# Product stage of a graph kernel: the filter stays in PSUM until its product, and VectorE's row steps follow the product

### What does this kernel compute?

```python
bf = jnp.exp(coeff * (dist[:, None] - centers[None, :]) ** 2)
bf = ssp(bf @ W1 + b1)                      # ssp(x) = softplus(x) - log 2
bf = ssp(bf @ W2 + b2)                      # the filter
cut = jnp.where(dist < R_MAX, 0.5 * (jnp.cos(jnp.pi * dist / R_MAX) + 1.0), 0.0)
msg = h[src] * edge_feat * bf * cut[:, None]
agg = jax.ops.segment_prod(msg, dst, num_segments=n_nodes)
out = ssp(agg @ W3 + b3)
```

### What was edited?

The larger-of writes its result back into the PSUM half instead of into `a2`; the attributes are multiplied in there too, and the product reads its filter from PSUM. So PE may write a half again only after the product (`s_v`), not after the larger-of (`s_g4`), while ACT may reuse an `a2` buffer after the larger-of; `a2` has two buffers instead of three. VectorE makes larger-of, attributes and product of the next pair in a row, and then all eight row steps of the present one. The attribute load has a third piece where the last partition has fewer edges in a pair than the others (one pair in all), and the wait counts its pieces.

```diff
--- before.py
+++ after.py
@@ -1057,7 +1057,7 @@
             U = 4
             Q = 4
             R = 2
-            V = 3
+            V = 2
             C8 = 2 * C4
             hgat = sbt("hgat", [P, U, C8, D])
             prod_e = sbt("prod_e", [P, R, C8, D])
@@ -1091,6 +1091,8 @@
             wt_row = wt_d.rearrange("(a b) -> a b", a=1)
             run_rows = run_d[0:EP, :].rearrange("(p k) d -> p k d", k=EPP)
             stored_in = lambda r: 16 * len(range(r, PAIRS, U))
+            whole_ef = lambda f: (f + 1) * C8 <= KL
+            ef_done = lambda f: 16 * sum(2 + (i * C8 < KL and not whole_ef(i)) for i in range(f % Q, f + 1, Q))
 
             with nc.Block() as block:
                 @block.sync
@@ -1111,13 +1113,16 @@
 
                     def load_ef(f):
                         if f < PAIRS:
-                            n = width(f)
-                            of_pairs, top = (ef_whole, P) if f < KL // C8 else (ef_most, P - 1)
+                            n = width(f) // P
                             if f >= Q:
                                 sp.wait_ge(s_fin, f - Q + 1)
-                            for p0, p1 in ((0, 112), (112, top)):
-                                sp.dma_start(ef4[p0:p1, f % Q, 0:n].rearrange("p (c d) -> p c d", d=D),
-                                             of_pairs[p0:p1, f * C8:f * C8 + n // P, :]).then_inc(s_ei[f % Q], 16)
+                            cuts = [(0, 112, n), (112, P if whole_ef(f) else P - 1, n)]
+                            if f * C8 < KL and not whole_ef(f):
+                                cuts.append((P - 1, P, KL - f * C8))
+                            for p0, p1, m in cuts:
+                                rows_of = ef_most if p1 < P else ef_whole
+                                sp.dma_start(ef4[p0:p1, f % Q].rearrange("p (c d) -> p c d", d=D)[:, 0:m],
+                                             rows_of[p0:p1, f * C8:f * C8 + m, :]).then_inc(s_ei[f % Q], 16)
 
                     for r in range(Q):
                         load_dist(r)
@@ -1192,7 +1197,7 @@
                             n = width(f)
                             act.wait_ge(s_z24, f + 1)
                             if f >= V:
-                                act.wait_ge(s_v, f - V + 1)
+                                act.wait_ge(s_g4, f - V + 1)
                             nc.scalar.activation(a2[:, f % V, 0:n], ps2[f % 2][:, 0:n], ACT.Relu, bias=soft_max[:],
                                                  scale=-1.0).then_inc(s_r2, 1)
 
@@ -1238,7 +1243,7 @@
                         pe.wait_ge(s_l14, f.value(1, 1))
                         pe.wait_ge(s_x14, f.value(1, 1))
                         if f.reg is not None or f.const >= 2:
-                            pe.wait_ge(s_g4, f.value(1, -1))
+                            pe.wait_ge(s_v, f.value(1, -1))
                         z = ps2[f.parity()]
                         for a in range(0, n, BLK):
                             nc.tensor.matmul(z[:, a:a + BLK], one_b[:], c2_b[:], start=True, stop=False)
@@ -1280,19 +1285,17 @@
 
                     def larger(f):
                         if f < PAIRS:
-                            n = width(f)
-                            l = a2[:, f % V, 0:n]
+                            z = ps2[f % 2][:, 0:width(f)]
                             dve.wait_ge(s_l24, f + 1)
-                            nc.vector.scalar_tensor_tensor(l, ps2[f % 2][:, 0:n], -LN2, l, ALU.add, ALU.max
+                            nc.vector.scalar_tensor_tensor(z, z, -LN2, a2[:, f % V, 0:width(f)], ALU.add, ALU.max
                                                            ).then_inc(s_g4, 1)
 
                     def times_ef(f):
                         if f < PAIRS:
-                            n = width(f)
-                            l = a2[:, f % V, 0:n]
+                            z = ps2[f % 2][:, 0:width(f)]
                             dve.wait_ge(s_g4, f + 1)
-                            dve.wait_ge(s_ei[f % Q], 32 * (f // Q + 1))
-                            nc.vector.tensor_tensor(l, l, ef4[:, f % Q, 0:n], ALU.mult).then_inc(s_fin, 1)
+                            dve.wait_ge(s_ei[f % Q], ef_done(f))
+                            nc.vector.tensor_tensor(z, z, ef4[:, f % Q, 0:width(f)], ALU.mult).then_inc(s_fin, 1)
 
                     def products(f):
                         if f < PAIRS:
@@ -1302,7 +1305,7 @@
                             if f >= R:
                                 dve.wait_ge(s_run, 2 * (f - R) + 2)
                             nc.vector.tensor_tensor(prod_e[:, f % R, 0:n], hgat[:, f % U, 0:n],
-                                                    a2[:, f % V, 0:n * D].rearrange("p (c d) -> p c d", d=D), ALU.mult
+                                                    ps2[f % 2][:, 0:n * D].rearrange("p (c d) -> p c d", d=D), ALU.mult
                                                     ).then_inc(s_v, 1)
 
                     def run_on(b):
@@ -1341,9 +1344,9 @@
                     products(0)
                     for f in range(PAIRS):
                         larger(f + 1)
-                        run_on(2 * f)
                         times_ef(f + 1)
                         products(f + 1)
+                        run_on(2 * f)
                         run_on(2 * f + 1)
                     last = rows_e[:, (PAIRS - 1) % U, width(PAIRS - 1) // P - 1, :]
                     dve.wait_ge(s_run, NB)
```

### What does the profiler show before the change?

One profiled execution on the slowest core, in us unless ns is written; L12 is line 12 of the kernel. 1 busy time (PEld: TensorE's weight loads), 2 busy tenths in 40 slices (PEclk: granted clock), 3 DMA queues, 4 the chain that ended last, 5 costly groups with the idle time before them and its releaser, 6 DMA issues. The chain is left out here.

```text
span 4528.5 us, 61171 instructions
## 1 busy us (share of the span) xinstructions
PE 3408.6 (75%) x21477; PEld 2777.7 (61%) x21477; DVE 3296.5 (73%) x5077; ACT 2868.4 (63%) x3071; POOL 1931.8 (43%) x1883
## 2 busy tenths in 40 slices
PE   5888889789999999984666666666666666666642
PEld 4777777578878878873555555555555555555532
DVE  9999999645555554553777777777777777777774
ACT  3666666434444444435787787787777777777853
POOL 6222000411101111215666666666666666666633
PEclk7888888899999999996877777777778777778775
DMA  4444434679989989974666666666666666666631
GB/s 139 130 131 133 129 126 132 227 252 302 304 284 303 303 288 306 321 236 138 179 182 175 180 179 177 182 178 176 184 176 178 183 176 179 182 176 179 180 103 56
DMA packets 363338, 876.54 MB, mean 194 GB/s; under 512 B 54729, under 2 KB 213694, under 8 KB 363173
## 3 DMA queue, kind: packets, MB, share of 16 engines
q1 hardware_dynamic: 272469, 739.79, 50.7%
q0 software_dynamic: 59936, 119.71, 13.8%
q10 hardware_dynamic: 30768, 15.26, 1.1%
HBM read 653.46 MB, written 221.09 MB: 193 GB/s over the span
## 5 line engine op out<-in xcount | busy, mean ns | idle before, releaser
L1139 POOL DMA_INDIRECT hgat<-x_rows,edge_src x1564 | 1481.4, 947 | 833.4 <-issue 435.4
L864 PE MATMUL psum<-wide,hp 128*128 128x490 f32 x4704 | 1104.9, 396 | 54.7 <-DVE hp L952 31.7
L864 PEld LDWEIGHTS psum<-wide,hp 128*128 128x128 f32 x4704 | 890.5, 190 | 250.2 <-DVE hp L952 34.4
L800 ACT CAST wide<-gran 128x1470 fp32r<-128x1470 bf16 x336 | 478.0, 1423 | 612.2 <-PE psum L864 605.1
L1244 PE MATMUL psum<-c_b,one_b 96*128 96x512 bf16 x391 | 213.2, 545 | 762.2 <-ACT a L1188 761.2
L947 DVE CAST wide<-gran 128x1960 fp32r<-128x1960 bf16 x336 | 446.8, 1331 | 446.7 <-PE psum L864 431.9
L609 PEld LDWEIGHTS psum<-hi_hot,lo_hot 128*128 128x128 bf16 x7840 | 544.9, 155 | 219.1 <-issue 73.3
L1322 DVE TENSOR_SCALAR psum<-rows_e,edge_same,edge_first 128x128 f32<-128x128 f32 x1564 | 644.6, 412 | 42.5
L1248 PEld LDWEIGHTS psum<-v_sb,excess 128*128 128x128 f32 x3128 | 628.9, 280 | 36.8
L525 ACT CAST stage<-psum 128x490 bf16<-128x490 f32 x784 | 451.8, 576 | 308.7 <-PE psum L609 297.7
L609 PE MATMUL psum<-hi_hot,lo_hot 128*128 128x49 bf16 x7840 | 573.1, 219 | 95.6 <-DVE hi_hot L401 94.1
(11 more groups left out here) (220 smaller groups left out, 3644.5 us busy)
## 6 DMA issues: line engine op xcount, KB each, us to landing
gran<-step_counts SPq DMA_DIRECT2D x336, 857.5 KB
dist<-weight_by_step SPq DMA_DIRECT2D x195, 512.0 KB
running_products<-rows_e SPq DMA_DIRECT2D x195, 512.0 KB
step_counts<-stage SPq DMA_DIRECT2D x112, 857.5 KB
ef<-in_edge_attr SPq DMA_DIRECT2D x195, 448.0 KB
hgat<-x_rows,edge_src POOLq DMA_INDIRECT x1564
kn<-keep_and_norm_of_steps SPq DMA_DIRECT2D x48, 490.0 KB
ef<-in_edge_attr SPq DMA_DIRECT2D x171, 64.0 KB
```

The source lines that it names most:

```text
L800: nc.scalar.copy(wide[:, i % WIDE, :, NEARC:SB], gran[:, i % RING, :, NEARC:SB]).then_inc(s_wf, 1)
L864: last = nc.tensor.matmul(y, hps[:, 7 * g + i, part, :], wide[:, r, :, i * IS:(i + 1) * IS], start=first, stop=last_)
L1139: pool.indirect_dma_start(out=hgat[:, f % U, c, :], out_offset=None, in_=x1_d, in_offset=bass.IndirectOffsetOnAxis(ap=edge_src[:, 2 * f + ...
```

### How fast was the old version?

| | us |
|---|---|
| median of 3 runs | 4639.37 |
| lowest, highest | 4533.64, 5200.62 |
| the profiled execution's own time | 4530.54 |
| its span | 4528.5 |

### Did it help?

The kernel now needs 16.6% more time.

| | before | after |
|---|---|---|
| median, us | 4588.04 (10 runs, 4530.56 to 5200.62) | 5286.53 (10 runs, 5255.12 to 5293.51) |
| the profiled execution's own time, us | 4530.54 | 5294.89 |
| its span, us | 4528.5 | 5293.0 |

The changed kernel takes 1.1657 times as long (95% interval 1.1631 to 1.1682). This ratio leaves out the disturbed executions, which the medians hold, so it goes with the 4530.56 to 4536.72 us of the kernel before's five fastest runs rather than with 4588. The profiled executions are 764.5 us apart in their spans.

The account below looks back on a forecast made before the run. A two-pair loop through product, gathers, ReLU and larger-of was the bound: 11.73 to 10.3 us a pair, 196 pairs saving 275 us from about 4,535, giving 4,260; with 30 allowed, 4,290 us, 8 in 10 between 4,200 and 4,590.

Parts of the forecast that it names:

- PE isn't what ACT waits for: Product stage, ACT's second ReLU: second layer's matmuls ruled out, since PE had gone on at 2916.83, ReLU began at 2919.72.
- The ReLU hangs on GpSimd's last gather: Product stage: ACT's second ReLU follows GpSimd's last gather (2917.09, 0.95 long) by 1.7 us.
- the unnamed wait: Product stage: ACT idle 2.5 us a pair before its second ReLU, with no releaser in the profile.
- The release comes 1.7 us after the last gather: Product stage: gathers until 2918.04, ReLU at 2919.72; this delay was kept in the forecast loop.
- the loop of two pairs: Product, gathers, ReLU, larger-of, product: 23.47 us; with the product 2.9 us sooner, 20.6 us, 10.3 a pair.
- GpSimd's 10.0 us a pair fit below a period of 10.3: Product stage: GpSimd's eight gathers at 1.25 us (10.0) fit below the forecast 10.3 us a pair.
- The product frees the PSUM half early enough: Filter held in PSUM costs nothing: the freeing product ended at 2908.06, the next second layer began at 2910.2.
- operands in PSUM cost under 0.1 us each: DVE in the product stage: operands in PSUM should cost it under 0.1 us each.
- The other side: ReLU's wait independent of product: gain vanishes, PSUM operands and held PE add 0.6 us a pair, 4,650 us; slower-by-over-2% chance 0.11.

### Why was the prediction wrong?

The main cause: PE's signal that a second layer is finished comes late while GpSimd issues gathers without a pause, and the change makes two batches of eight gathers run into one. VectorE's new order brings two products within 9.84 us of each other, a batch takes 10.0 us, and so the stream lasts 19.7 us every second pair of blocks. ACT's ReLU of the second layer then waits 13 us for a layer whose matmuls had long been recorded. That wait holds 773 us more than before, the span 764.5. Without gathers the changed kernel took 4146.8 us, and with one wait more, which lets GpSimd go on only when PE's signal is through, 4627.0 instead of 5286.5. With the new order alone, PE's release and the filter as before, it took 4978.3 us.

- **PE isn't what ACT waits for.** The prediction ruled out the second layer because PE's records had moved on before the ReLU began. This step was half wrong. The matmuls as recorded weren't the limit, but PE's signal was what ACT waited for: an engine's records having moved on doesn't say that its signal is out.
- **The ReLU hangs on GpSimd's last gather.** Right in kind: with the gathers replaced by plain loads the unnamed wait was gone in both kernels (the kernel before went from 4543.3 to 4075.8 us). It isn't always the last gather: with the new order alone 60 of 88 such waits ended before it.
- **The release comes 1.7 us after the last gather, so the loop of two pairs falls from 23.5 to 20.6 us.** This step failed. The 1.7 us were read in a rhythm where GpSimd pauses 2.0 us after each eight gathers, so that the release falls into the pause. The sum kept the 1.7 us while it brought the product 2.9 us forward. Eight gathers take 9.7 us from the first one's start to the last one's end, so a period of 10.3 us leaves a pause of 0.6 us, shorter than the 1.7 us that the release needs: the next batch begins before it. The hold then lasted for sixteen gathers, not eight, and the loop came to 31.8 us.
- **GpSimd's 10.0 us a pair fit below a period of 10.3.** On average they do. But the period isn't even: two products came 9.84 us apart and then 22 us passed. The second product had ended by 2918.52, when the eighth gather was still being issued (to 2918.63), and so the batches joined.
- **The product frees the PSUM half early enough, and operands in PSUM cost under 0.1 us each.** Right: the filter in PSUM with the old order took 4552.0 us, and the three VectorE operations kept their 1.22 to 1.23 us. Without gathers the whole change cost some 71 us, by one run each on two chips.
- **The other side was named, but not priced.** The case that the ReLU's wait doesn't hang on the product ended at 4650 us, since it only let the gain vanish. That a wait of unknown origin could grow with what released it wasn't among the cases.

The trace of the kernel before had the sign of it, at the stage's start, where all 32 gathers of the first four pairs go out in one stream:

```profile
2077.91 1.88 PE L1233 MATMUL psum<-dist,v_sb 128*128 128x512 f32 x4
...
2094.93 0.94 POOL L1139 DMA_INDIRECT hgat<-x_rows,edge_src  x1 [0.30 <-issue]
...
2100.91 1.11 ACT L1196 ACTIVATE a<-psum,soft_max 128x1024 f32<-128x1024 f32 x1 [23.93 <-remote]
```

PE had gone on from the first second layer at 2077.91, and its ReLU waited 23.93 us, until 5.0 us after the last gather had ended. The wait's length went with the stream's, and that is what the forecast needed.

The same stream, which began at 2055.98, also shows a limit of this account. SyncE's loads of distances wait there for PE's first layers:

```profile
2065.70 0.34 SPq L1109 DMA_DIRECT2D dist<-weight_by_step  x1
...
2071.12 0.34 SPq L1109 DMA_DIRECT2D dist<-weight_by_step  x1
...
2100.96 0.32 SPq L1109 DMA_DIRECT2D dist<-weight_by_step  x1
```

Two first layers whose records ended at 2065.67 and 2071.10 released the first two loads within 0.03 us, in the midst of the gathers. Only the signals of the first second layer and of the first layer behind it came late. So a stream of gathers doesn't hold every signal of PE, and no run says what makes the difference.

What stays open: the new order alone took 4978.3 us and the two parts together 5286.5, so that the PSUM half adds 308 us there, while with the old order it added 21, by one run. The 308 us stand in the same wait, 937.7 us with the new order alone and 1273.5 with both, since with the order alone most releases came before the stream's end. Why they did isn't shown; there 91 of the 1,564 gathers took 1.6 us instead of 0.95, in the changed kernel none. Nor do the runs tell whether the hold comes from the gather as such or from a GpSimd queue that never pauses, since GpSimd's plain DMAs were both plain and short (0.535 us), nor whether PE's signals were late or the true ends of its matmuls.

### What carries over to other kernels?

Before an engine that releases transfers is made faster, compare the spacing of two such releases with the length of the batch that each sets off, here 9.84 against 10.0 us: where the batches meet, a wait that was short because of the pause between them can last for both. Compare also the pause that the forecast leaves with the delay of the release that has to fall into it, here 0.6 against 1.7 us. A wait with no named releaser isn't a constant; find the place in the same trace where its suspected cause is largest, and see how long it is there. A wait added to the issuing engine can give time back, here 660 of the 5286.5 us.

### What did the runs show of the hardware?

The signal of a second layer came 16 us after the end of its matmuls' records (2915.6 to 2931.52), and 23 us at the stage's start (2078.1 to 2100.91), while GpSimd issued gathers of 128 rows at one every 1.25 us. With eight gathers and a pause of 2.0 us the ReLU behind it began 1.7 us after the last gather's end. Signals of first layers came within 0.03 us during such a stream, where no second layer had gone before. With the same bytes loaded by SyncE, or by GpSimd's plain DMAs at 0.535 us each, a late signal was not seen: ACT's waits before that ReLU then ended with PE's matmuls, 2.3 us at the longest from 2800 to 3100 us.
